# A graph network and a four-layer encoder on one core: layer pairs without a loop, and one slab for wi and wo

### What is the reference?

```python
x = x + gnn(layernorm(x), ...)
h = layernorm(x)
for i in range(4):                       # D = 768, 12 heads of 64, F = 96
    nx = rmsnorm(h, ln1[i])
    q, k, v = nx @ attn_q[i], nx @ attn_k[i], nx @ attn_v[i]
    attn = softmax(q @ k.T + bias)       # each head
    h = h + (attn @ v) @ attn_o[i]
    nx = rmsnorm(h, ln2[i])
    y = relu(nx @ ffn_wi[i]) @ ffn_wo[i]
    if i in (1, 3):
        y = y + moe_ffn(nx, gate_w, moe_w1, moe_w2)   # 8 experts, top 2
    h = h + y
return x + rmsnorm(h, ln_f)
```

### What does the change do?

The loop over layer pairs is written out on every engine, so that slab numbers, ring buffers and semaphore values are constants, and the last layer leaves out what the loop did for a layer that doesn't follow: two slabs, one half of the transposes with its high and low parts. A dense layer's `wi` (576 columns) and `wo` (768 columns) share one slab, so a pair has 23 slabs, and in a dense layer the position after it already holds the next layer's first slab. VectorE splits no half slab between the adds of a residual; ScalarE's split there is left out in a dense layer. In the norms the high parts come ahead of a sum of squares, and after an attention VectorE computes its low parts ahead of the norm's start. The four `keep_busy` matmuls ahead of the second transposes are gone. `slot(it, pos)` is the slab number modulo 4, and `pair_round` and all splits are changed to it.

```diff
@@ -40,20 +40,20 @@
 NBUCKET = 32
 RING = 4
 GNN_SLABS = 4 * GH
-PAIR_SLABS = 24
-SLABS = GNN_SLABS + L // 2 * PAIR_SLABS + 2
+PAIR_SLABS = 23
+SLABS = GNN_SLABS + L // 2 * PAIR_SLABS
 REL = 2 * N - 1
 BW = REL - P + 1
 MASKED = -1e30
 BIG = 3e38
-FIRST_POS = (0, 10)
-WI_POS = (8, 18)
-WO_POS = (9, 23)
+FIRST_POS = (0, 9)
+WI_POS = (8, 17)
+WO_POS = (8, 22)
+WO_AT = (KC * F, 0)
 WI_WIDTH = (F, F + NE)
-W1_POS, W2_POS = 19, 21
-AHEAD = 2
+W1_POS, W2_POS = 18, 20
 LAST_BANKS = (6, 4, 5)
 EXPERT_BANK = (2, 1, 3, 0, 1, 2)
...
@@ -275,9 +276,11 @@
         def slab_shape(pos):
-            if pos in WI_POS:
-                return P, KC * WI_WIDTH[WI_POS.index(pos)]
-            if pos in WO_POS:
+            if pos == WI_POS[0]:
+                return P, KC * F + D
+            if pos == WI_POS[1]:
+                return P, KC * WI_WIDTH[1]
+            if pos == WO_POS[1]:
                 return F, D
             return P, SLAB
...
@@ -291,13 +294,17 @@
         def cols(half):
             return slice(half * HALF, (half + 1) * HALF)
+        def pair_slab(it, pos):
+
+            return it * PAIR_SLABS + (GNN_SLABS + pos)
+
+        def slot(it, pos):
+
+            return pair_slab(it, pos) % RING
+
         def pair_round(it, pos):
-            return it * (PAIR_SLABS // RING) + (GNN_SLABS // RING + pos // RING + 1)
-
-        def pair_slab(it, pos):
-
-            return it * PAIR_SLABS + (GNN_SLABS + pos)
+            return pair_slab(it, pos) // RING + 1
         block = ctx.enter_context(nc.Block())
...
@@ -317,15 +324,13 @@
             def load_pos(it, pos):
                 rows, n = slab_shape(pos)
-                r = pos % RING
+                r = slot(it, pos)
                 sp.wait_ge(lo_ready[r], pair_round(it, pos) - 1)
                 sp.dma_start(raw[0:rows, r, 0:n], slabs[pair_slab(it, pos), 0:rows, 0:n])\
                     .then_inc(raw_loaded[r], 16)
-            for pos in range(AHEAD):
-                load_pos(0, pos)
-            with sp.Fori(0, L // 2) as it:
-                for pos in range(AHEAD, PAIR_SLABS + AHEAD):
+            for it in range(L // 2):
+                for pos in range(PAIR_SLABS):
                     load_pos(it, pos)
             for b in range(NB):
                 sp.wait_ge(final_ready, b + 1)
...
@@ -478,13 +483,13 @@
             def norm_begin(m, weight):
                 squares(m, 0)
+                act_high(m, 0, weight)
                 squares(m, 1)
-                act_high(m, 0, weight)
                 squares(m, 2)
             def norm_end(m, weight, row=None, between=None):
+                act_high(m, 1, weight)
                 squares(m, 3)
-                act_high(m, 1, weight)
                 if row is not None:
                     act.wait_ge(rstd_ready, m + 2)
...
@@ -622,16 +627,17 @@
                     context_high(ly, 4)
                     probT_copy(ly, 5)
                     context_high(ly, 5)
-                    split_pos(it, p0 + 10)
+                    if par == 1:
+                        split_pos(it, p0 + 10)
                     norm_begin(m + 1, ln2(ly))
                     norm_end(m + 1, ln2(ly), it * 3 + 3 if par == 1 else None, lambda: split_pos(it, p0 + 11))
                     if par == 0:
-                        act.wait_ge(slab_used, pair_slab(it, WI_POS[0] + 1))
+                        act.wait_ge(wi_full, it + 1)
                         nc.scalar.activation(hid_hi[0:F, KC, :], bank[0][0:F, 0:N], ACT.Relu)\
                             .then_inc(base_hi_ready, 1)
-                        split_pos(it, p0 + 11)
+                        split_pos(it, p0 + 10)
                         norm_begin(m + 2, ln1(ly + 1))
                         continue
...
@@ -667,9 +673,13 @@
                         expert_high(f)
                         if f + 4 < KC:
                             expert_gelu(f + 4)
-                    split_pos(it, PAIR_SLABS)
-                    split_pos(it, PAIR_SLABS + 1)
-                    norm_begin(m + 2, ln1(ly + 1))
+                    if ly + 1 < L:
+                        split_pos(it, PAIR_SLABS)
+                        split_pos(it, PAIR_SLABS + 1)
+                        norm_begin(m + 2, ln1(ly + 1))
+                    else:
+                        for g in range(3):
+                            squares(m + 2, g)
             squares(2 * L + 1, 3)
...
@@ -954,10 +964,8 @@
                     else:
                         ins = nc.vector.tensor_tensor(t, bank[g][:, 0:HALF], t, ALU.add)
                     ins.then_inc(res_ready, 1)
-                    if g == (3 if scale else 2):
+                    if g == (3 if scale else 2) and weight is not None:
                         act_low(m, 0, weight)
-                    if g == 2 and between is not None:
-                        between()
             def gate_weights(it, between):
...
@@ -991,8 +999,7 @@
                                         ALU.mult).then_inc(cw_ready, 1)
             act_low(1, 0, ln1(0))
-            dense = 1 + H + 1
-            with own.loop(0, L // 2, 2 * dense + 11) as it:
+            for it in range(L // 2):
                 for par in range(2):
                     ly = it * 2 + par
                     p0 = FIRST_POS[par]
...
@@ -1057,25 +1064,23 @@
                     context_low(ly, 5)
                     add_blocks(m + 1, ln2(ly),
                                [(o_part, ly * 2 + 1), (slab_used, pair_slab(it, p0 + 7)),
-                                (o_part, ly * 2 + 2), (slab_used, pair_slab(it, p0 + 8))],
-                               between=lambda: split_half(it, p0 + 10, 0))
-
-
+                                (o_part, ly * 2 + 2), (slab_used, pair_slab(it, p0 + 8))])
+
+
+                    act_low(m + 1, 1, ln2(ly))
                     rms_start(m + 1)
-                    act_low(m + 1, 1, ln2(ly))
                     dve.wait_ge(rstd_ready, m + 3)
                     if par == 0:
                         dve.wait_ge(base_hi_ready, ly + 1)
                         nc.vector.scalar_tensor_tensor(hid_lo[0:F, KC, :], bank[0][0:F, 0:N], 0.0,
                                                        hid_hi[0:F, KC, :].bitcast(F32), ALU.max, ALU.subtract)\
                             .then_inc(base_lo_ready, 1)
-                        split_half(it, p0 + 10, 1)
                         add_blocks(m + 2, ln1(ly + 1),
                                    [(out_part, it * 5 + 1), (out_part, it * 5 + 2), (out_part, it * 5 + 3),
                                     (slab_used, pair_slab(it, WO_POS[0] + 1))], scale=True)
                         continue
-                    split_half(it, p0 + 10, 1)
+                    split_pos(it, p0 + 10)
                     dve.wait_ge(slab_used, pair_slab(it, WI_POS[1] + 1))
                     dve.wait_ge(rms_row_ready, it * 3 + 3)
                     nc.vector.scalar_tensor_tensor(base[0:F, :], bank[0][0:F, 0:N], 0.0, rms_row[0:F, :],
...
@@ -1121,8 +1126,9 @@
                         if f == 2:
                             split_pos(it, p0 + 12)
                     expert_low(KC - 1)
-                    split_pos(it, PAIR_SLABS)
-                    add_blocks(m + 2, ln1(ly + 1),
+                    if ly + 1 < L:
+                        split_pos(it, PAIR_SLABS)
+                    add_blocks(m + 2, ln1(ly + 1) if ly + 1 < L else None,
                                [(out_part, it * 5 + 4), (slab_used, pair_slab(it, W2_POS + 1)),
                                 (out_part, it * 5 + 5), (slab_used, pair_slab(it, WO_POS[1] + 1))])
...
@@ -1365,7 +1371,7 @@
             keep_busy(15)
             turn_tokens(1, 0)
-            with pe.Fori(0, L // 2) as it:
+            for it in range(L // 2):
                 for par in range(2):
                     ly = it * 2 + par
                     p0 = FIRST_POS[par]
...
@@ -1482,18 +1488,17 @@
                     output(3, late)
                     low_part(WI_POS[par])
-                    wi = WI_POS[par] % RING
+                    wi = slot(it, WI_POS[par])
                     width = WI_WIDTH[par]
                     by_features(bank[0][0:width, 0:N], wi, 0, width, width=width, ready=low(m + 1), chunks=early)
-                    keep_busy(4)
                     turn_tokens(m + 1, 1)
                     if par == 1:
                         low_part(W1_POS)
                         for f in range(2):
-                            by_features(bank[EXPERT_BANK[f]][:, 0:N], W1_POS % RING, f * P, (f + 1) * P, chunks=early)
+                            by_features(bank[EXPERT_BANK[f]][:, 0:N], slot(it, W1_POS), f * P, (f + 1) * P, chunks=early)
                     by_features(bank[0][0:width, 0:N], wi, 0, width, width=width, ready=low(m + 1), chunks=late)\
-                        .then_inc(slab_used, 1)
+                        .then_inc(slab_used if par else wi_full, 1)
                     if par == 1:
                         row_of_rms(it * 3 + 3)
```

(53 more changed lines are left out.)

### What did one profiled run look like?

One profiled execution on the slowest core, in us unless ns is written; L12 is line 12 of the kernel. 1 busy time (PEld: TensorE's weight loads), 2 busy tenths in 40 slices (PEclk: granted clock), 3 DMA queues, 4 the chain that ended last, 5 costly groups with the idle time before them and its releaser, 6 DMA issues.

```text
span 736.0 us, 12525 instructions
## 1 busy us (share of the span) xinstructions
PE 673.6 (92%) x4348; PEld 616.6 (84%) x4348; DVE 507.4 (69%) x1300; ACT 396.9 (54%) x715; POOL 18.0 (2%) x32
## 2 busy tenths in 40 slices
PE   2889976999999998989999899999899998999995
PEld 2768965999999997979888798889898888888894
DVE  4998717957769586568772797638497637865485
ACT  3205624464745646427654575656666536756563
POOL 2001000000000000010000000000000000000000
PEclk9999997999999999999999999999999999999998
DMA  9437874537344372207233164303552312552031
GB/s 326 189 129 121 171 224 171 198 122 280 112 188 167 141 287 97 100 16 283 88 132 119 65 211 136 123 17 130 197 197 95 129 65 86 190 194 81 9 121 43
DMA packets 15993, 105.78 MB, mean 144 GB/s; under 512 B 2460, under 2 KB 2620, under 8 KB 6464
## 3 DMA queue, kind: packets, MB, share of 16 engines
q1 hardware_dynamic: 12400, 91.35, 34.2%
q0 software_dynamic: 2720, 13.17, 7.4%
q10 hardware_dynamic: 816, 0.55, 0.2%
HBM read 101.13 MB, written 3.93 MB: 143 GB/s over the span
## 4 chain that ended last, share of the span: by engine, by line
issue 64%; PE 18%; DVE 8%; DMA 6%; ACT 2%; POOL 1%; SPq 0%; DVEq 0%; POOLq 0%; ACTq 0%
DMA av<-in_avec 5%; PE bank L1143 5%; PE bank L1144 5%; PE bank L1145 5%; PE bank L1235 3%; DVE elu L845 3%; DVE w_lo L688 2%; DMA raw<-in_slabs 1%; DVE h_nat L845 1%; ACT w_hi L395 1%; DVE prod L745 1%; POOL rs_out L348 1%; ACT elu L446 0%; DVE act_lo L712 0%; DVE v_nat L1133 0%
## 5 line engine op out<-in xcount | busy, mean ns | idle before, releaser
L395 ACT ACTIVATE w_hi<-raw 128x2304 fp32r<-128x2304 f32 (+2 forms) x82 | 161.7, 1990 | 30.0 <-DMA raw<-in_slabs 16.9
L688 DVE TENSOR_TENSOR w_lo<-raw,w_hi 128x2304 fp32r<-128x2304 f32 (+3 forms) x61 | 142.2, 2333 | 24.2 <-ACT w_hi L395 23.5
L1143 PE MATMUL bank<-act_hi,w_hi 128*128 128x256 f32 (+2 forms) x384 | 114.5, 298 | 7.2 <-DVE act_lo L714 5.0
L1143 PE MATMUL bank<-w_hi,hid_hi 128*128 128x384 f32 (+1 forms) x328 | 112.8, 344 | 2.8 <-DVE hid_lo L1105 2.3
L1143 PE MATMUL bank<-w_hi,act_hi 128*128 128x384 f32 x312 | 109.3, 350 | 5.0 <-DVE act_lo L712 3.9
L1145 PE MATMUL bank<-w_hi,hid_lo 128*128 128x384 f32 (+1 forms) x328 | 110.0, 335 | 0.0
L1144 PE MATMUL bank<-w_lo,hid_hi 128*128 128x384 f32 (+1 forms) x328 | 109.8, 335 | 0.0
L1144 PE MATMUL bank<-act_lo,w_hi 128*128 128x256 f32 (+2 forms) x384 | 108.3, 282 | 0.0
L1145 PE MATMUL bank<-act_hi,w_lo 128*128 128x256 f32 (+2 forms) x384 | 108.2, 282 | 0.0
L1144 PE MATMUL bank<-w_lo,act_hi 128*128 128x384 f32 x312 | 105.4, 338 | 0.0
L1145 PE MATMUL bank<-w_hi,act_lo 128*128 128x384 f32 x312 | 105.3, 338 | 0.0
(11 more groups left out here) (147 smaller groups left out, 949.6 us busy)
## 6 DMA issues: line engine op xcount, KB each, us to landing
raw<-in_slabs SPq DMA_DIRECT2D x74, 1152.0 KB, 5.1
av<-in_avec POOLq DMA_DIRECT2D x8, 768.0 KB, 4.5
dist_dram<-dist POOLq DMA_DIRECT2D x1, 3066.0 KB, 47.4
bias<-dist_dram POOLq DMA_DIRECT2D x1, 2304.0 KB, 10.0
raw<-in_slabs SPq DMA_DIRECT2D x6, 288.0 KB, 2.9
res<-in_x SPq DMA_DIRECT2D x2, 384.0 KB, 3.7
av<-in_a POOLq DMA_DIRECT2D x1, 768.0 KB, 4.6
out<-v_nat SPq DMA_DIRECT2D x2, 384.0 KB, 2.3
```

Source lines behind the costliest of these rows:

```text
L395: nc.scalar.activation(w_hi[0:rows, r, 0:n], raw[0:rows, r, 0:n], ACT.Copy)\
L688: nc.vector.tensor_tensor(w_lo[0:rows, r, 0:n], raw[0:rows, r, 0:n], w_hi[0:rows, r, 0:n].bitcast(F32), ALU.subtract)\
L1143: nc.tensor.matmul(to, a_hi, b_hi, start=start, stop=False)
```

### How long did it take before?

| what | before |
|---|---|
| time, median of 3 | 739.54 us (737.86 to 742.66) |
| profiled execution, its own time | 737.69 us |
| its span | 736.0 us |
| mean granted TensorE clock | 0.984 |
| TensorE busy, whole span | 673.6 us (92%) |
| VectorE busy | 507.4 us (69%) |
| ScalarE busy | 396.9 us (54%) |
| queue of the slabs, share of 16 DMA engines | 34.2% |
| encoder from 335 us on: PE waits for `act_lo` L714 | 4.2 us in 10 waits |
| encoder: PE waits for `v_nat` L592 | 2.7 us in 4 waits |
| encoder: PE waits put down to issue | 2.7 us in 2 waits |
| encoder: PE waits for `hid_lo` L1105 | 2.3 us in 2 waits |
| encoder: PE waits for `res` L955 and L952 | 2.0 us in 6 waits |

### Did it help?

The edit saved 1.1% of the run time.

| what | before | after |
|---|---|---|
| time, median of 4 | 739.40 us (737.86 to 742.66) | 731.60 us (729.30 to 733.15) |
| ratio to before, 95% interval | | 0.9886 [0.9839, 0.9933] |
| profiled execution, its own time | 737.69 us | 730.09 us |
| its span | 736.0 us | 728.3 us |
| TensorE busy | 673.6 us | 667.5 us |

The kernel became 7.8 us faster. TensorE's work fell by 6.1 us. The four idle matmuls of each layer (1.05 us together, a `keep_busy(4)`) and the six last transposes (0.82 us) make about 5.0 us of that; the rest is small changes elsewhere, the graph part among them. TensorE's waits in the attentions are still there: the profile puts 2.9 us in 4 waits at L1360 down to issue now, where it named `v_nat` before, 2.7 us in 4. Busy time doesn't say which stretch gave the time, because the instructions left out also stood in waits. The stretches between the transposes do.

What follows compares the result with a forecast made beforehand. TensorE, busy 92% of the span, sets the encoder's pace, so only work taken off it and waits ended sooner count. Sum: 2.6 + 4.4 - 1.6 + 0.8 = 6.2 us off 739.5, giving 733.3 us, range 730.0 to 737.5 us.

Steps and rivals of the forecast that it cites:

- The loop's turn: Turn of the layer-pair loop: TensorE idles 1.65 and 1.13 us on issue only; written out, 2.6 us gained.
- The dense layers: After attention: without splits and idle matmuls, second transposes start about 1.3 us sooner; 2.2 us per layer, 4.4 us gained.
- The expert layers: Same earlier start, but norm's power, spread and slab split some 0.7 us later, no slack at the logits; counted as nothing.
- The layer starts: Low parts wait for the norm's start, which waits for later squares: 0.4 us lost in each of four layers, 1.6 us.
- The end: End of the program: six transposes leave TensorE's path, 0.8 us gained.
- The other side: Layer starts: late norm holds VectorE back, stopping TensorE 2 us or more a layer; expert layers lose 1 us each: 742 us.

### Why was the prediction right, and which terms were off?

The forecast was 733.3 us, a gain of 6.2 us; measured were 731.6 us against 739.4 us, a gain of 7.8 us or 1.1%. The forecast gave a gain below 1% the better chance, 0.62 against 0.34 for more; the median came out just on the other side, and the interval of the measured gain, 0.7 to 1.6%, holds both.

**The main cause.** The gain that lasted has two large parts, waits ended after the attention in the dense layers and the turn of the loop. The stretch after each attention in the two dense layers, from the first to the second transposes of the residual, fell from 5.65 to 3.28 us, and the one behind it by 0.45 us: 5.6 us together. The cost of the loop's turn vanished: with nothing but the loop written out, the stretch around it fell from 12.54 to 9.28 us, 3.3 us. About 0.6 us more came at the end. Against that, the new order at the end of the norms (ScalarE's last sum of squares behind the high parts, VectorE's start of the norm behind the low parts) cost 5.1 us of the encoder's time: with that order put back the encoder took 393.8 instead of 398.9 us and the kernel 726.83 instead of 731.60 us. It ate nearly the whole 3.6 us that the expert layers had won in the same place, and 1.6 us at the layer starts.

**The loop's turn (forecast 2.6 us of gain): right in mechanism, 0.7 us too small.** The term was read from the two idle times that the profile put down to issue, 1.65 and 1.13 us. The kernel with only the loop written out gained 3.26 us there. The distance between starts says it better than the idle time, since a matmul's end is modelled:

```profile
527.22 0.34 PE L1145 MATMUL bank<-w_hi,hid_lo 128*128 128x384 f32 x1
529.21 0.38 PE L1143 MATMUL bank<-act_hi,w_hi 128*128 128x256 f32 x1 [1.65 <-issue]
...
530.38 0.49 PE L1180 MATMUL bank<-ident,res 128*128 128x128 f32 x3
532.00 0.55 PE L1180 MATMUL bank<-ident,res 128*128 128x128 f32 x3 [1.13 <-issue]
```

In the kernel before, the product behind the turn began 1.99 us after the one ahead of it, where neighbours of that kind follow at 0.17 us, and the fourth transpose began 1.62 us after the first, where three take about 0.29 us. That is 1.8 + 1.3 = 3.1 us. The turn also held an activation table load of 1.28 us on ScalarE ahead of a sum of squares; written out, it moved to a place ahead of an idle time of ScalarE. That it cost TensorE anything is not shown.

**The dense layers (forecast 4.4 us): right in mechanism, 1.2 us too small.** The forecast named three things: the split ahead of the last add, the four idle matmuls, and ScalarE's split ahead of the high parts. It put the first two together at 1.3 us a layer and the adds behind the dense branch at 0.3 us; for the third it had TensorE's wait of 0.42 us "and its like", which leaves 0.6 of its 2.2 us. In fact ScalarE's high parts began 1.68 us after the transposes before and 0.42 us after them now. Their lateness held TensorE's product and also VectorE's low parts, and through them the add behind. Put back alone, ScalarE's share (a sum of squares and a slab's split ahead of the high parts) moved the second transposes by 1.07 us. That is most of the term's miss: the split and the matmuls measured 1.1 us, and the stretch with the adds behind the dense branch gained 0.45 us.

Each of the three alone loses 0.9 to 1.1 of the 2.4 us: first to second transposes took 3.28 us in the changed kernel, 4.39 with VectorE's split back, 4.17 with the idle matmuls back, 4.35 with ScalarE's order and split back. Two of them together, the split and the matmuls, took 4.40 us, no more than the split alone. All three, which is the kernel before, took 5.65 us, so ScalarE's share adds 1.25 us to the split's 1.11: its lateness comes ahead of the split on VectorE's chain. The add comes by VectorE's chain and the transposes' turn by TensorE's own, side by side; the later one sets the time. So taking out the matmuls alone would not have helped while the split stayed, and the change gained because it shortened both chains.

**The expert layers (forecast no gain): right in the sum, with luck.** The forecast had the start earlier by about as much as in the dense layers, 1.3 us, and the norm's power later by 0.7 us relative to the transposes, found no slack there and counted nothing. Both sizes were too small. The layers won 1.8 us between the transposes; the power began 3.01 instead of 1.07 us after the second transposes, 1.9 us later. They lost 0.29 us at the norm's row and 1.44 us behind it, of which 1.18 us is TensorE's wait for the gate's logits. That 1.8 and 1.7 us nearly cancel was not worked out. The chain that does it: the last sum of squares stands behind three high parts on ScalarE, and the norm's start behind three low parts on VectorE, so the norm's power comes later; ScalarE idles 1.48 us for it, and only then runs the spread, a slab's split of 2.11 us, the row and the logits. Before, the logits ended at 698.39 us and their reader began at 698.47 us: there was no slack to spend. With the old order at the end of the norms put back, the stretch behind the row fell from 26.64 to 25.19 us and the wait was gone.

**The layer starts (forecast 0.4 us lost in each): right.** Second transposes to row took 4.28 instead of 3.89 us, and 3.88 to 3.89 us with the old order back. The mechanism is the one forecast: in the first layer VectorE's low parts began 2.51 instead of 1.55 us after the second transposes, directly behind the norm's start.

**The end (forecast 0.8 us): about right.** From the last norm's row to the end the changed kernel is 0.8 us slower than before, while the same expert work cost 1.44 us more one pair earlier, so about 0.6 us were won. With the end of the norms put back, which takes that cost away, the stretch took 38.23 us, 0.6 us less than the 38.82 us before; but the kernel with only the loop written out, which leaves the end as it was, took 39.15 us, so the size is sure to some 0.3 us only.

**The other side (forecast: 742 us if VectorE falls behind at the layer starts).** It didn't come: the four attentions grew by only 0.27 us in all, and by 0.23 us with nothing but the loop written out.

The slab shared by wi and wo was never put back by itself. By the kernel's text it is what lets the next layer's first slab be split ahead of the adds; neither this nor a gain of its own through fewer loads was measured.

### What carries over to other kernels?

When a step waits for two chains, one on its own engine and one on another, look for work to take from both: here each of three pieces, put back alone, cost about 1 us of a gain of 2.4, and the two that lie on different chains cost together no more than one. Before a sum is moved behind other work to start that work sooner, follow the sum to its last reader: the norm's sum was needed two engines further on, by a chain with 0.08 us of slack, and putting the norm's end back in its old order made the kernel 4.8 us faster. A loop of two long rounds still costs its turn, here 3.3 us at a place where TensorE was otherwise busy. Idle matmuls should go only together with the wait that they bridge: with the split in place the encoder took 1.3 us more without them, with the split gone 3.4 us less.

### What did the runs show of the hardware that was not expected?

With VectorE's split back and the idle matmuls left out, TensorE idled 0.96 us, ran 0.87 us of transposes and idled 0.65 us, and then its granted clock was 0.50 (1.2 GHz) for about 3 us: products of 0.28 to 0.36 us took 0.42 to 0.53 us, and that dense layer's stretch from the second transposes to the next ones took 7.24 instead of 6.63 us. The other dense layer showed the same. With the four idle matmuls in that gap the clock stayed at 1.00. In the changed kernel the first of the two gaps is closed, the second is still 0.65 us, and the clock stayed at 1.00 from 406 to 412 us without the matmuls. So with the split in place the matmuls were worth 0.6 to 0.7 us in a dense layer, as a bridge, and with the wait gone they cost 0.9 us a layer.
